# Attention joints, x's homes, a two-product K times V and both ends of the feed-forward, on one core

## Chip, cores, metric

One core of one Trainium2 chip runs the whole program as one launch. The metric is the device time in microseconds of that core, lower is better.

## What is computed

Three residual blocks on x of 4 x 1024 x 1024 (batch, token, channel): a linear attention with 32 heads of width 32, a decayed running mean over time with keys from x and values from a second input ("wkv"), and a feed-forward block on the best-scored half of the tokens of each batch.

```python
q = relu(heads(ln(x) @ Wq)); k = relu(heads(ln(x) @ Wk)); v = heads(ln(x) @ Wv)
vk  = einsum('bhen,bhdn->bhed', pad(v, one row of 1), k)
out = einsum('bhed,bhdn->bhen', vk, q)
x = x + (out[:, :, :-1] / (out[:, :, -1:] + EPS)) @ Wproj + b_proj
x = x + wkv(w, u, k=ln(x), v=ctx)          # a scan over the 1024 tokens
idx = top_k(ln(x) @ w_r + b_r, 512)
h = gelu(ln(x)[idx] @ w1 + b1)
x = x.at[idx].add(h @ w2 + b2)
```

## The kernel before

Everything is float32 in effect: each operand of a large product is split into a high and a low part (type fp32r), and `product3` (L56 to L60) issues three matmuls: high by high (L58), high by low (L59) and low by high (L60), into one bank of PSUM. ScalarE makes the high parts, VectorE subtracts to make the low ones.

`attention_phase` (L63) takes the four batches one after the other. In batch b, TensorE's program is:
- Eight groups g of 128 channels. Each goes over the eight token tiles t: `k_and_v` (L970) makes K and V of the tile, 24 products of 256 columns; two steps later `k_times_v` (L985) adds the tile to the head matrices, three products of 130 columns (128 of V, and a column of ones for the denominator). Group 0 also transposes the normalized x tile two steps ahead (`turn_xa`, L936, transposes L946); ScalarE's `high_xt` and VectorE's `low_xt` (L426) split the result. x's tiles come through two buffers `xa`; VectorE does statistics and norm (`stats_a`, `norm_a`, L412 to L421), POOL the power of -1/2 (`deviation_a`, L696).
- Sixteen queries u (`query`, L998), each followed by `numerator_denominator` of the one before (L1014). VectorE's `attend` (L448) forms the quotient, `low_o` (L459, L461) the low part of a row tile of it for the projection.
- Sixteen `project` steps (L1033), with `turn_k` (transposes of the next block's keys), `add_x1` (L467), `norm_x1` on VectorE and `deviation_x1` (L700) on POOL for the finished row tiles.

Beside this the engines do the wkv block and the token choice of batch 0 in small portions: 16 units, eight rows, scores, rank, order (POOL's indirect stores, L713), gather. Their places are written as ticks, `TICKS = 112` to a batch: one for each pass of `k_and_v`, one for each query, two for each projection step. The order on each queue is written out by hand; semaphores carry the dependences. SP issues nearly all loads and stores, in its own program order.

`wkv_ffn_phase` (L1103) then runs `up` (L1704) and `down` (L1714) for the four batches, 128 places to a batch, with the wkv block of batches 1 to 3 beside them. `add` (L1568) sums the halves, and `scatter_rows` (L1357) writes the rows with four indirect stores. At its start SP loads constants and weights, VectorE turns the tokens' numbers to integers (L1651), `norm(0, 0)` (L1635) feeds the first transposes (L1746).

## Time and profile before

| what | value |
|---|---|
| median of three runs | 3351.45 us (3342.51 to 3353.43) |
| profiled execution | 3344.48 us, its span 3342.7 us |
| TensorE busy | 95% of the span, 17,408 matmuls |
| VectorE, ScalarE, POOL busy | 56%, 29%, 13% |
| mean granted clock of TensorE | 0.976 of full speed |

The attention takes the span up to about 1782 us, the feed-forward the rest. "Released by" names the engine or transfer whose event ended a wait. The clock column gives the mean of a stretch, where the two levels are 1.2 GHz (0.5) and 2.4 GHz (1). In rows of the timeline the number in brackets is the idle time just before.

### The profile page before, as it was taken

How to read it: one execution, taken by the hardware profiler on the slowest of the kernel's cores; microseconds unless marked ns; L12 is line 12 of the kernel's file. 1: busy time of each engine (PE TensorE's matmuls, PEld its weight loads, DVE VectorE, ACT ScalarE, POOL GpSimd, SP SyncE). 2: the span in 40 equal slices, each digit the busy share in tenths (PEclk: the TensorE clock that was granted, in tenths of full speed). 3: DMA queues.
4: the chain of work that ended last, by engine and by line, in shares of the span. 5: the costliest groups of instructions: out<-in, count | busy, mean ns of one | idle time of the engine just before them, and what ended most of it. 6: DMA issues, size and time to landing. Idle time of an engine off the chain costs nothing. (4 is left out here: it accounts for less than half of the span.)

```text
span 3342.7 us, 43509 instructions
## 1 busy us (share of the span) xinstructions
PE 3160.7 (95%) x17408; PEld 2750.3 (82%) x17408; DVE 1887.7 (56%) x2953; ACT 973.8 (29%) x1718; POOL 432.1 (13%) x254
## 2 busy tenths in 40 slices
PE   7999989999899999899995999989998999999998
PEld 6997789987799878899874787868876888778886
DVE  5226553367853578544755875687755886631111
ACT  3222223322233222322113553245512554111110
POOL 3333221200222102112110000100001000010000
PEclk9999999999999999999997999989999999999999
DMA  6766647664476554677536667856685766865552
GB/s 255 279 249 245 207 169 271 237 227 178 158 268 238 207 212 150 226 297 277 202 132 227 224 237 258 312 209 226 243 320 200 257 236 242 302 227 191 198 190 101
DMA packets 222999, 759.08 MB, mean 227 GB/s; under 512 B 18128, under 2 KB 116688, under 8 KB 171216
## 3 DMA queue, kind: packets, MB, share of 16 engines
q1 hardware_dynamic: 146640, 693.36, 56.1%
q10 hardware_dynamic: 70528, 46.15, 4.3%
q0 software_dynamic: 5632, 16.80, 1.3%
q8 instruction: 139, 2.28, 0.3%
q14 instruction: 60, 0.49, 0.0%
HBM read 580.05 MB, written 188.78 MB: 230 GB/s over the span
## 5 line engine op out<-in xcount | busy, mean ns | idle before, releaser
L58 PE MATMUL att_ps<-att_w,att_act_hi 128*128 128x256 f32 x2048 | 596.6, 291 | 0.0
L59 PE MATMUL att_ps<-att_w,att_act_hi 128*128 128x256 f32 x2048 | 582.1, 284 | 0.0
L60 PE MATMUL att_ps<-att_w,att_act_lo 128*128 128x256 f32 x2048 | 582.0, 284 | 0.0
L58 PE MATMUL mix_o_ps<-mix_down_w,mix_h_hi 128*128 128x512 f32 x1024 | 410.7, 401 | 45.5 <-issue 24.3
L58 PE MATMUL att_ps<-att_act_hi,att_w 128*128 128x512 f32 x1024 | 407.9, 398 | 21.3 <-issue 17.6
L58 PE MATMUL mix_hy_ps<-mix_xT_hi,mix_up_w 128*128 128x512 f32 x1024 | 402.4, 393 | 8.3 <-DVE mix_xT_lo L1639 8.3
L59 PE MATMUL mix_o_ps<-mix_down_w,mix_h_hi 128*128 128x512 f32 x1024 | 404.9, 395 | 0.0
L60 PE MATMUL mix_o_ps<-mix_down_w,mix_h_lo 128*128 128x512 f32 x1024 | 404.8, 395 | 0.0
L60 PE MATMUL att_ps<-att_act_hi,att_w 128*128 128x512 f32 x1024 | 403.0, 394 | 0.0
L59 PE MATMUL att_ps<-att_act_lo,att_w 128*128 128x512 f32 x1024 | 402.0, 393 | 0.0
L60 PE MATMUL mix_hy_ps<-mix_xT_hi,mix_up_w 128*128 128x512 f32 x1024 | 399.8, 390 | 0.0
L59 PE MATMUL mix_hy_ps<-mix_xT_lo,mix_up_w 128*128 128x512 f32 x1024 | 399.4, 390 | 0.0
L58 PEld LDWEIGHTS att_ps<-att_w,att_act_hi 128*128 128x128 f32 x2048 | 395.8, 193 | 0.0
L59 PEld LDWEIGHTS att_ps<-att_w,att_act_hi 128*128 128x128 f32 x2048 | 395.8, 193 | 0.0
L60 PEld LDWEIGHTS att_ps<-att_w,att_act_lo 128*128 128x128 f32 x2048 | 394.5, 193 | 0.0
L433 DVE SCALAR_TENSOR_TENSOR attk_kv_lo<-att_ps,attk_kv_hi 128x128 fp32r<-128x128 f32 x256 | 74.2, 290 | 455.7 <-ACT attk_kv_hi L806 455.7
L1389 ACT ACTIVATE mix_h<-mix_hy_ps,mix_b 128x512 f32<-128x512 f32 x128 | 88.3, 690 | 782.1 <-PE mix_hy_ps L60 773.5
L58 PEld LDWEIGHTS mix_o_ps<-mix_down_w,mix_h_hi 128*128 128x128 f32 x1024 | 196.2, 192 | 90.0 <-issue 39.6
L1573 DVE TENSOR_TENSOR mix_h_lo<-mix_h,mix_h_hi 128x512 fp32r<-128x512 f32 x128 | 88.4, 691 | 319.9 <-ACT mix_h_hi L1393 319.9
L58 PEld LDWEIGHTS att_ps<-att_act_hi,att_w 128*128 128x128 f32 x1024 | 194.5, 190 | 64.1 <-issue 22.2
L455 DVE RECIPROCAL att_rden<-att_rden 128x512 f32<-128x512 f32 x64 | 214.5, 3352 | 44.5 <-ACT att_rden L826 44.5
L1568 DVE TENSOR_TENSOR mix_acc<-mix_o_ps,mix_acc 128x512 f32<-128x512 f32 x224 | 151.3, 688 | 152.0 <-PE mix_o_ps L60 151.8
(198 smaller groups left out, 5035.8 us busy)
## 6 DMA issues: line engine op xcount, KB each, us to landing
mix_up_w<-w_split SPq DMA_DIRECT2D x128, 1024.0 KB, 5.2
mix_down_w<-w_split SPq DMA_DIRECT2D x64, 2048.0 KB, 7.8
att_w<-w_att SPq DMA_DIRECT2D x52, 2048.0 KB, 7.9
w_split<-attk_stage_pair SPq DMA_DIRECT2D x64, 1024.0 KB, 4.8
attk_stage_raw<-w_ffn SPq DMA_DIRECT2D x64, 512.0 KB, 9.0
w_att<-att_w SPq DMA_DIRECT2D x12, 2048.0 KB, 11.8
att_xa<-x SPq DMA_DIRECT2D x32, 512.0 KB, 4.2
both_x<-w_kvqp SPq DMA_DIRECT2D x16, 1024.0 KB, 7.7
```

The costliest lines, as they stand in the source:

```text
L58: pe.matmul(out, w_hi, x_hi, start=start, stop=False)
L59: pe.matmul(out, w_hi, x_lo, start=False, stop=False)
L60: return pe.matmul(out, w_lo, x_hi, start=False, stop=stop)
L433: dve.scalar_tensor_tensor(kv_lo[:, t, 0:P], bank[:, 0:P], 0.0, kv_hi[:, t, 0:P].bitcast(F32), ALU.max, ALU.subtract)
L455: dve.reciprocal(rden[:], rden[:]).then_inc(den_turned, 1)
L1389: act.activation(h[:, f % 2, :], hy_ps[:, N % 3, :], ACT.Gelu_apprx_tanh, bias=b1[:, N % 32:N % 32 + 1]).then_inc(h_ready, 1)
L1568: dve.tensor_tensor(acc[:, t, cols], o_ps[:, t, :], acc[:, t, cols], ALU.add).then_inc(added, 1)
L1573: dve.tensor_tensor(h_lo[:, f, :], h[:, f % 2, :], h_hi[:, f, :].bitcast(F32), ALU.subtract).then_inc(h_lo_ready, 1)
```

## The change

K times V becomes two products: the high part of K against the high and low V side by side (260 columns from one tile `kv` of both), and low K against high V; VectorE adds the two halves in `head_blocks`. `project(b, 0)` is moved ahead of `numerator_denominator(15)`, and the first two `low_o` two queries earlier. x gets four homes; three tiles are normalized during the projection before; in group 0 `low_xt` of the next tile goes ahead of the statistics of a later one, and wkv's ticks skip that group (`TICKS = 104`). At the start the identity has its own semaphore, and VectorE makes the first low part of the weights. In the feed-forward the constants are waited for at later places, and the last `down` goes in another order, with each row tile stored as it is done.

```diff
-TICKS = 112
+TICKS = 104
...
-            kv_hi = kk.sb("kv_hi", [P, TT, 258], F32R)
-            kv_lo = kk.sb("kv_lo", [P, TT, 258], F32R)
+            kv = kk.sb("kv", [P, 2, TT, 258], F32R)
+            kv_hi, kv_lo = kv[:, 0], kv[:, 1]
...
+            early.sb("under_q_hi", [P, C])
+            xa_third = early.sb("xa_third", [P, C])
...
+        x_homes = (xa_pair[:, 0, :], xa_pair[:, 1, :], xa_third[:], x_tok[:, 0, :])
...
-        UNIT_AT = [TICKS + 12 + 14 * U for U in range(UNITS)]
+        UNIT_AT = [TICKS + 4 + 14 * U for U in range(UNITS)]
...
         def kv_tick(b, g, t):
-            return b * TICKS + g * TT + t
+            return b * TICKS + (g - 1) * TT + t if g else -1
 
         def q_tick(b, u):
-            return b * TICKS + 64 + u
+            return b * TICKS + 56 + u
 
         def p_ticks(b, i):
-            return (b * TICKS + 80 + 2 * i, b * TICKS + 81 + 2 * i)
+            return (b * TICKS + 72 + 2 * i, b * TICKS + 73 + 2 * i)
+        HOME = (0, 1, 2, 0, 1, 3, 0, 1)
...
             def load_xa(b, t):
-                n = b * 8 + t
-                if n >= 2:
-                    sp.wait_ge(tr_done, n - 1)
-                sp.dma_start(xa[:, t % 2, :], x[b * T + t * P:b * T + (t + 1) * P, :]).then_inc(xa_in[t % 2], 16)
+                if t in (3, 4, 6, 7):
+                    sp.wait_ge(tr_done, b * 8 + t - 2)
+                elif b and t < 2:
+                    sp.wait_ge(tr_done, b * 8 - 1 + t)
+                elif b and t == 2:
+                    sp.wait_ge(nd_done, b * 16)
+                elif b:
+                    sp.wait_ge(x1_stored[0], b * 4 * 16)
+                    sp.wait_ge(xn_ready, b * 8 - 1)
+                sp.dma_start(xa(t), x[b * T + t * P:b * T + (t + 1) * P, :]).then_inc(xa_in[HOME[t]], 16)
...
+            load_xa(0, 0)
+            sp.dma_start(ident[:], ident_in).then_inc(ident_in_place, 16)
+            load_xa(0, 1)
             load_raw(0)
-            sp.dma_start(ident[:], ident_in).then_inc(const_in, 16)
+            load_xa(0, 2)
+            load_raw(1)
+            load_xa(0, 3)
...
-                        if g == 0 and t + 2 < TT:
-                            load_xa(b, t + 2)
+                        if g == 0 and t < 2:
+                            load_xa(b, t + 4)
+                        if g == 0 and t in (2, 3):
+                            load_xa(b, t + 4)
...
+                        if b and g == 0 and t == 0:
+                            store_x1(b - 1, 6)
                         if b and g == 0 and t == 2:
-                            store_x1(b - 1, 6)
...
-                    if i in (4, 6) and b + 1 < B:
+                    if i in (4, 6, 8) and b + 1 < B:
                         load_xa(b + 1, i // 2 - 2)
+                    if i == 14 and b + 1 < B:
+                        load_xa(b + 1, 3)
...
+                dve.tensor_copy(kvb[:, 0:P], vk[:, 130:258]).then_inc(kvb_step, 1)
+                dve.tensor_tensor(kvb[:, 0:P], vk[:, 0:P], kvb[:, 0:P], ALU.add).then_inc(kvb_step, 1)
+                dve.tensor_tensor(kvb[:, 0:P], kvb[:, 0:P], mask[:], ALU.mult).then_inc(kvb_made, 1)
...
-            dve.wait_ge(const_in, 112)
+            dve.wait_ge(w_hi_ready, 1)
+            dve.tensor_tensor(w[:, 0, 1, :], w_raw[:, 0, :], w[:, 0, 0, :].bitcast(F32), ALU.subtract).then_inc(w_lo_ready, 1)
+            low_xt(0, 0)
+            stats_a(0, 2)
+            norm_a(0, 2)
...
+                dve.memset(kv_hi[:, 0:3, 256:258].bitcast(F32), 1.0).then_inc(ones_set, 1)
...
-                        if g == 0 and (t >= 1 or b == 0):
-                            low_xt(b, t)
                         if t:
                             low_kv(b, g, t - 1)
                         elif g:
                             low_kv(b, g - 1, TT - 1)
                         if b and g == 0 and t == 0:
                             add_x1(b - 1, 7)
-                        if g == 0 and t + 2 < TT:
-                            stats_a(b, t + 2)
-                            norm_a(b, t + 2)
+                        if g == 0 and t == 2:
+                            dve.wait_ge(tr_done, b * 8 + 3)
+                            dve.memset(kv_hi[:, 3:TT, 256:258].bitcast(F32), 1.0).then_inc(ones_set, 1)
+                            stats_a(b, t + 3)
+                        if g == 0 and t + 1 < TT:
+                            low_xt(b, t + 1)
+                        if g == 0 and t == 0:
+                            stats_a(b, 3)
+                        if g == 0 and t <= 4:
+                            norm_a(b, t + 3)
...
-                    if u == 15:
-                        low_o(b, 0)
+                    if u >= 14:
+                        low_o(b, u - 14)
-                low_o(b, 1)
...
+                        if i in (8, 10, 12):
                             stats_a(b + 1, i // 2 - 4)
-                        if i in (9, 11):
+                        if i in (9, 11, 13):
                             norm_a(b + 1, i // 2 - 4)
...
-            deviation_a(0, 0)
-            low_w(0)
-            deviation_a(0, 1)
+            for t in range(3):
+                deviation_a(0, t)
+            pool.wait_ge(w_lo_ready, 1)
             low_w(1)
...
-            act.wait_ge(start_set, 3)
...
-                        if g == 0 and (t >= 1 or b == 0):
-                            high_xt(b, t)
+                        if g == 0 and t + 1 < TT:
+                            high_xt(b, t + 1)
...
-                    if u == 15:
-                        high_o(b, 0)
+                    if u >= 14:
+                        high_o(b, u - 14)
-                high_o(b, 1)
...
-                mm = product3(pe, ps[:, 4 + g % 2, 0:130], kv_hi[:, t, 0:P], kv_lo[:, t, 0:P],
-                              kv_hi[:, t, P:258], kv_lo[:, t, P:258], t == 0, t == TT - 1)
+                both = ps[:, 4 + g % 2, 0:260].rearrange("p (a n) -> p a n", a=2)
+                if t == 0:
+                    pe.matmul(both, kv_hi[:, t, 0:P], kv[:, :, t, P:258], start=True, stop=False)
+                mm = pe.matmul(ps[:, 4 + g % 2, 0:130], kv_lo[:, t, 0:P], kv_hi[:, t, P:258], start=False, stop=False)
+                if t:
+                    mm = pe.matmul(both, kv_hi[:, t, 0:P], kv[:, :, t, P:258], start=False, stop=t == TT - 1)
                 mm.then_inc(vk_done if t == TT - 1 else kv_free, 1)
...
-                    pe.wait_ge(q_lo_ready, b * 16 + 16)
+                    last = max(u for u in range(UNITS) if (b * 64 + 64 + u) % 3 == h)
+                    pe.wait_ge(q_lo_ready, b * 16 + last + 1)
...
-            pe.wait_ge(const_in, 112)
+            pe.wait_ge(ident_in_place, 16)
...
+                project(b, 0)
                 numerator_denominator(b, 15)
-                    project(b, i)
+                    if i:
+                        project(b, i)
...
+        LAST_ORDER = ((0, 0), (0, 1), (0, 2), (1, 0), (1, 1), (1, 2), (0, 3), (1, 3))
+            load_up(0)
             sp.dma_start(w_col[:], w_in).then_inc(const_in, 16)
             sp.dma_start(u_col[:], u_in).then_inc(const_in, 16)
-            load_up(0)
-            load_up(1)
+            sp.dma_start(b1[:], b1_in).then_inc(b1_in_place, 16)
             for s in range(2):
                 load_k(16 + s)
                 load_v(16 + s)
-            sp.dma_start(tok[:], tok_in).then_inc(const_in, 16)
-            sp.dma_start(b_r[:], br_in.rearrange("(a n) -> a n", a=1).to_broadcast([P, 1])).then_inc(const_in, 16)
-            sp.dma_start(w_r[:], wr_in.rearrange("(a n) -> a n", a=1).to_broadcast([P, C])).then_inc(const_in, 16)
-            sp.dma_start(tie[:], tie_in).then_inc(const_in, 16)
-            sp.dma_start(b1[:], b1_in).then_inc(const_in, 16)
-            sp.dma_start(b2[:], b2_in.rearrange("(a n) -> a n", a=1).to_broadcast([P, C])).then_inc(const_in, 16)
-            for N in range(2, 4):
-                load_up(N)
-            for c in range(2):
-                load_down(0, c)
+            load_up(1)
+            sp.dma_start(tok[:], tok_in).then_inc(late_in, 16)
+            sp.dma_start(b_r[:], br_in.rearrange("(a n) -> a n", a=1).to_broadcast([P, 1])).then_inc(late_in, 16)
+            load_up(2)
+            load_down(0, 0)
+            sp.dma_start(b2[:], b2_in.rearrange("(a n) -> a n", a=1).to_broadcast([P, C])).then_inc(late_in, 16)
+            load_up(3)
+            sp.dma_start(w_r[:], wr_in.rearrange("(a n) -> a n", a=1).to_broadcast([P, C])).then_inc(late_in, 16)
+            sp.dma_start(tie[:], tie_in).then_inc(late_in, 16)
+            load_down(0, 1)
...
-                pool.wait_ge(added, (b + 1) * CH * 8)
+                if b < B - 1:
+                    pool.wait_ge(added, (b + 1) * CH * 8)
+                    if b == B - 1:
+                        pool.wait_ge(added, (B * CH - 1) * 8 + LAST_ORDER.index((1, t)) + 1)
                     pool.indirect_dma_start(out, bass.IndirectOffsetOnAxis(mine[:, b % 2, t:t + 1], 0), acc[:, t, :], None).then_inc(rows_stored, 16)
...
-            act.wait_ge(const_in, 128)
             for place in range(FIRST, LAST):
+                if place == FIRST + 6:
+                    act.wait_ge(const_in, 32)
+                    act.wait_ge(b1_in_place, 16)
...
-            dve.wait_ge(const_in, 128)
-            for a in range(1, B):
-                dve.tensor_scalar(tok_i[:, a, :], tok[:], float(a * T), None, ALU.add).then_inc(start_set, 1)
-            dve.tensor_tensor(wu_col[:], w_col[:], u_col[:], ALU.add).then_inc(start_set, 1)
-            dve.wait_ge(start_set, 7)
+                if place == FIRST + 2:
+                    dve.wait_ge(const_in, 32)
...
+                if place == 1:
+                    dve.wait_ge(late_in, 80)
...
-                    if r == 11:
+                    if r == 11 and number < B * CH - 1:
                         down(number, 0, 3, (0, 1, 2, 3))
-                    if r >= 12:
+                    if r >= 12 and number < B * CH - 1:
                         down(number, 1, r - 12, (0, 1, 2, 3))
+                    if r >= 11 and number == B * CH - 1:
+                        c, t = ((1, 0), (1, 1), (1, 2), (0, 3), (1, 3))[r - 11]
+                        down(number, c, t, (0, 1, 2, 3))
```

Three places in the orders of the engines. **TensorE, the joint of batch 3's queries and its projection.** `att_q_hi` products are numerator_denominator's, `att_w` ones the projection's. Before:

```order
L58 MATMUL att_ps<-att_q_hi,att_kvb_hi 128x512 [waits att_o_done,att_q_lo_ready]
L59 MATMUL att_ps<-att_q_lo,att_kvb_hi 128x512
...
L60 MATMUL att_ps<-att_q_hi,att_kvb_lo 128x512
L58 MATMUL att_ps<-att_act_hi,att_w 128x512 [waits att_q_lo_ready,att_os_lo_ready,att_wp_in0]
L59 MATMUL att_ps<-att_act_lo,att_w 128x512
```

After:

```order
L59 MATMUL att_ps<-att_act_lo,att_w 128x512
L60 MATMUL att_ps<-att_act_hi,att_w 128x512
L58 MATMUL att_ps<-att_q_hi,att_kvb_hi 128x512 [waits att_o_done,att_q_lo_ready]
...
L60 MATMUL att_ps<-att_q_hi,att_kvb_lo 128x512
L58 MATMUL att_ps<-att_act_hi,att_w 128x512 [waits att_o_done,att_os_lo_ready,att_wp_in0]
```

The 24 products of `project(0)` now stand ahead of the last six of numerator_denominator; those are followed by `project(1)`.

**VectorE, group 0 of batch 2**, from the end of the statistics of the batch before (`att_b_var`) on. `att_a_stats` to `att_xa` are a tile's statistics and norm, `both_x` and `both_extra` wkv's, `att_act_lo` is low_xt. Before:

```order
L474 TENSOR_SCALAR att_b_var<-att_b_mv 128x1 [waits att_b_step]
L412 BN_STATS att_a_stats<-att_xa 128x6 [waits att_xa_in0]
...
L421 TENSOR_SCALAR att_xa<-att_xa,att_a_mv,att_a_rstd 128x1024 [waits att_a_rstd_ready]
L497 TENSOR_SCALAR both_x<-both_x,att_wu_col 128x512 [waits both_y_ready,both_gapped]
L501 MEMSET both_extra 128x1
L426 TENSOR_TENSOR att_act_lo<-att_ps,att_act_hi 128x8x128 [waits att_xt_hi]
```

After:

```order
L510 TENSOR_SCALAR att_b_var<-att_b_mv 128x1 [waits att_b_step]
L458 TENSOR_TENSOR att_act_lo<-att_ps,att_act_hi 128x8x128 [waits att_xt_hi]
L444 BN_STATS att_a_stats<-att_xa 128x6 [waits att_xa_in0]
...
L453 TENSOR_SCALAR att_xa<-att_xa,att_a_mv,att_a_rstd 128x1024 [waits att_a_rstd_ready]
L465 SCALAR_TENSOR_TENSOR attk_kv<-att_ps,attk_kv 128x128 [waits att_kv_hi_ready]
```

low_xt has moved ahead of a tile's statistics and norm, and wkv's operations are gone from here.

**POOL, batch 3, from the scores on.** `att_s_rstd` belongs to the scores, `order` are the indirect stores, `att_b_rstd` is deviation_x1. Before:

```order
L709 TENSOR_TENSOR att_s_rstd<-att_s_var,att_minus_half 128x8 [waits both_s_var_ready]
L704 TENSOR_TENSOR att_x_tok<-att_x_tok,att_bias 128x1024 [waits att_x_in0]
L704 TENSOR_TENSOR att_x_tok<-att_x_tok,att_bias 128x1024 [waits att_x_in1]
L713 DMA order<-att_tok_i,att_rank_i 1024x1 [waits both_order_ready]
L713 DMA order<-att_tok_i,att_rank_i 1024x1 x7
L721 DMA both_x<-out,both_mine 128x1024 [waits both_filled,both_ranked,both_first_stored,both_chosen_in]
```

After:

```order
L756 TENSOR_TENSOR att_s_rstd<-att_s_var,att_minus_half 128x8 [waits both_s_var_ready]
L760 DMA order<-att_tok_i,att_rank_i 1024x1 [waits both_order_ready]
L760 DMA order<-att_tok_i,att_rank_i 1024x1 x7
L747 TENSOR_TENSOR att_b_rstd<-att_b_var,att_minus_half 128x1 [waits att_b_var_ready] x2
L768 DMA both_x<-out,both_mine 128x1024 [waits both_filled,both_ranked,both_first_stored,both_chosen_in]
```

The additions of the bias, which are at the third and fifth query, now come before the scores, and the order's stores stand directly ahead of the first two deviation_x1 of the projection.

## Rows read from the trace of the kernel before

**Rows 1.** The page's first part: busy us, share of the span, instructions.

```profile
PE 3160.7 (95%) x17408; PEld 2750.3 (82%) x17408; DVE 1887.7 (56%) x2953; ACT 973.8 (29%) x1718; POOL 432.1 (13%) x254
```

**Rows 2.** Waits of the whole span: engine line, releaser: us in total, times, longest.

```profile
PE att_ps L946 <- DVE att_act_lo L426: 43.4, 21, 7.8
PE att_ps L58 <- issue: 17.6, 4, 4.4
```

**Rows 3.** Timeline of TensorE and its weight loads: start us, us, engine, line, operation.

```profile
82.66 0.28 PE L60 MATMUL att_ps<-att_w,att_act_lo 128*128 128x256 f32 x1
82.78 0.22 PE L58 MATMUL att_ps<-attk_kv_hi 128*128 128x130 f32 x1
...
83.23 0.28 PE L59 MATMUL att_ps<-att_w,att_act_hi 128*128 128x256 f32 x1
...
82.67 0.19 PEld L58 LDWEIGHTS att_ps<-attk_kv_hi 128*128 128x128 f32 x1
82.78 0.19 PEld L59 LDWEIGHTS att_ps<-attk_kv_lo,attk_kv_hi 128*128 128x128 f32 x1
...
83.00 0.19 PEld L58 LDWEIGHTS att_ps<-att_w,att_act_hi 128*128 128x128 f32 x1
```

**Rows 4.** Batch 3's joint; last, a window: us, PE, PEld, DVE, ACT, POOL, clock, DMA, GB/s.

```profile
1679.55 1.22 DVE L461 TENSOR_TENSOR att_w<-att_o,att_w 128x1024 fp32r<-128x1024 f32 x1
...
1680.87 0.76 PE L58 MATMUL att_ps<-att_act_hi,att_w 128*128 128x512 f32 x1 [4.41 <-issue]
...
1679.00:1687.00 8.00, 6.13 (x16) 4.84 (x17) 7.97 (x8) 1.63 (x2) 0.00 (x0) 0.57 0.97 345
```

**Rows 5.** TensorE's waits in group 0 of batches 1, 2, 3; a window of batch 2.

```profile
PE att_ps L946 <- DVE att_act_lo L426: 9.2, 5, 3.7
...
PE att_ps L946 <- DVE att_act_lo L426: 11.2, 5, 5.7
...
PE att_ps L946 <- DVE att_act_lo L426: 11.4, 5, 5.7
...
901.00:909.00 8.00, 5.77 (x30) 5.80 (x31) 5.97 (x12) 2.17 (x3) 0.55 (x1) 0.57 0.33 84
```

**Rows 6.** Timeline of VectorE, group 0 of batch 2.

```profile
898.36 1.28 DVE L412 BATCH_NORM_STATS2 att_a_stats<-att_xa 128x6 f32<-128x512 f32 x2
...
901.86 1.22 DVE L426 TENSOR_TENSOR att_act_lo<-att_ps,att_act_hi 128x1024 fp32r<-128x1024 f32 x1
```

**Rows 7.** Timeline of the kernel's start.

```profile
13.18 1.97 PE L946 MATMUL att_ps<-both_ident,att_xa 128*128 128x128 f32 x8 [13.18 <-DMA att_b_r<-b_r]
15.29 4.49 POOL L682 TENSOR_TENSOR att_w<-both_x,att_w 128x2048 fp32r<-128x2048 f32 x1
15.35 4.97 DVE L421 TENSOR_SCALAR att_xa<-att_xa,att_a_mv,att_a_rstd 128x1024 f32<-128x1024 f32 x1 [6.14 <-POOL att_a_rstd L696]
...
22.96 1.94 PE L946 MATMUL att_ps<-both_ident,att_xa 128*128 128x128 f32 x8 [7.82 <-DVE att_act_lo L426]
```

**Rows 8.** Timeline of the feed-forward's start.

```profile
1804.43 0.32 DVE L1651 TENSOR_SCALAR mix_tok_i<-mix_tok 128x8 int32<-128x8 f32 x3 [16.04 <-DMA mix_b<-b]
...
1805.81 1.94 PE L1746 MATMUL mix_hy_ps<-both_ident,mix_xn 128*128 128x128 f32 x8 [23.84 <-DVE mix_xn L1635]
```

**Rows 9.** POOL's and SP's timelines, batch 3; issues: KB each, us to landing.

```profile
1605.19 1.17 POOL L713 DMA_INDIRECT order<-att_tok_i,att_rank_i  x1 [14.79 <-DVE att_rank_i L589]
...
1614.24 0.96 POOL L713 DMA_INDIRECT order<-att_tok_i,att_rank_i  x1 [0.31 <-issue]
...
1676.08 2.72 SPq L252 DMA_DIRECT2D att_act_lo<-w_att  x1
...
att_act_lo<-w_att SPq DMA_DIRECT2D x12, 1024.0 KB, 10.6
```

**Rows 10.** Timeline of POOL at the end: the last four indirect stores, first and last.

```profile
3330.38 0.95 POOL L1357 DMA_INDIRECT out<-mix_acc,both_mine  x1 [342.59 <-DVE mix_acc L1568]
...
3334.15 0.95 POOL L1357 DMA_INDIRECT out<-mix_acc,both_mine  x1 [0.30 <-issue]
```

More of the change, by code:

```diff
@@ L119, in attention_phase @@
             kk = Tools(nc, kv_only, "attk")
[L120 to L121 removed]
+            kv = kk.sb("kv", [P, 2, TT, 258], F32R)
+            kv_hi, kv_lo = kv[:, 0], kv[:, 1]
             stage_raw = kk.sb("stage_raw", [P, 2, C])
             stage_pair = kk.sb("stage_pair", [P, 2, 2, C], F32R)
+        with ExitStack() as before_queries:
+            early = Tools(nc, before_queries, "attx")
+            early.sb("under_q_hi", [P, C])
+            xa_third = early.sb("xa_third", [P, C])
         q_hi = m.sb("q_hi", [P, 2, HALF], F32R)
@@ L132, in attention_phase @@
         const_in, side_in, half_set, start_set = m.sem("const_in"), m.sem("side_in"), m.sem("half_set"), m.sem("start_set")
-        xa_in = [m.sem(f"xa_in{s}") for s in range(2)]
+        ident_in_place = m.sem("ident_in_place")
+        xa_in = [m.sem(f"xa_in{s}") for s in range(4)]
         a_step, a_var_ready, a_rstd_ready, xa_ready = m.sem("a_step"), m.sem("a_var_ready"), m.sem("a_rstd_ready"), m.sem("xa_ready")
@@ L178, in kv_tick, with xa, xa_loaded @@
         def kv_tick(b, g, t):
-            return b * TICKS + g * TT + t
+            return b * TICKS + (g - 1) * TT + t if g else -1
         def q_tick(b, u):
-            return b * TICKS + 64 + u
+            return b * TICKS + 56 + u
         def p_ticks(b, i):
-            return (b * TICKS + 80 + 2 * i, b * TICKS + 81 + 2 * i)
+            return (b * TICKS + 72 + 2 * i, b * TICKS + 73 + 2 * i)
         def project_tile(i):
             return i // 4 * 2 + i % 2, i // 2 % 2
+        HOME = (0, 1, 2, 0, 1, 3, 0, 1)
+        LOADS = [sum(h == s for h in HOME) for s in range(4)]
+        def xa(t):
+            return x_homes[HOME[t]]
+        def xa_loaded(b, t):
+            return b * LOADS[HOME[t]] + sum(HOME[e] == HOME[t] for e in range(t + 1))
         def slot(b, i):
@@ L616, in _ @@
                     for t in range(TT):
+                        if b == 0 and g == 0 and t == 5:
+                            dve.wait_ge(const_in, 96)
+                            dve.tensor_tensor(wu_col[:], w_col[:], wu_col[:], ALU.add).then_inc(start_set, 1)
+                            dve.tensor_copy(tok_i[:], tok[:]).then_inc(start_set, 1)
+                            dve.wait_ge(start_set, 3)
                         if b == 1 and g == 0 and t == 7:
@@ L738, in _ @@
                             deviation_x1(b - 1, 7)
-                        if g == 0 and t + 2 < TT:
-                            deviation_a(b, t + 2)
+                        if g == 0 and t <= 4:
+                            deviation_a(b, t + 3)
                         if b == 0 and g and t == 3:
@@ L749, in _ @@
                         low_w(9 + u // 2)
+                    if b == 0 and u == 0:
+                        pool.wait_ge(const_in, 96)
+                        pool.wait_ge(start_set, 3)
                     if u in (2, 4):
@@ L762, in _ @@
                         add_bias(b, i // 4 * 2 + i % 4 - 2)
-                    if b + 1 < B and i in (8, 10):
+                    if b + 1 < B and i in (8, 10, 12):
                         deviation_a(b + 1, i // 2 - 4)
@@ L797, in high_kv @@
                 act.wait_ge(kv_main, n + 1)
+                if g == 0 and t == 3:
+                    act.wait_ge(tr_done, b * 8 + 3)
                 if g == 0:
@@ L898, in _ @@
                 for u in range(UNITS):
+                    if b == 0 and u == 0:
+                        act.wait_ge(start_set, 3)
                     if u == 1:
@@ L945, in turn_xa @@
                 for c in range(KT):
-                    mm = pe.transpose(turn_ps[:, c // 4, c % 4 * P:c % 4 * P + P], xa[:, t % 2, c * P:(c + 1) * P], ident[:])
+                    mm = pe.transpose(turn_ps[:, c // 4, c % 4 * P:c % 4 * P + P], xa(t)[:, c * P:(c + 1) * P], ident[:])
                 mm.then_inc(tr_done, 1)
@@ L1360, in _ @@
             pool.wait_ge(half_set, 1)
-            pool.wait_ge(start_set, 7)
             for place in range(FIRST, LAST):
+                if place == 2:
+                    pool.wait_ge(start_set, 7)
                 if place > 2 and place % BATCH == 2:
@@ L1557, in add @@
             def add(D):
-                b, n, c, t = D // 64, D // 8 % CH, D // 4 % 2, D % 4
+                b, n = D // 64, D // 8 % CH
+                c, t = LAST_ORDER[D % 8] if D // 8 == B * CH - 1 else (D // 4 % 2, D % 4)
                 cols = slice(c * HALF, (c + 1) * HALF)
@@ L1714, in down @@
             def down(number, c, t, tiles):
-                D = number * 8 + c * 4 + t
+                D = number * 8 + (LAST_ORDER.index((c, t)) if number == B * CH - 1 else c * 4 + t)
                 pe.wait_ge(down_in[c], (number + 1) * 16)
-                if D >= 4:
-                    pe.wait_ge(added, D - 3)
+                if number == B * CH - 1 and c == 1:
+                    pe.wait_ge(added, number * 8 + LAST_ORDER.index((0, t)) + 1)
+                elif number or c:
+                    pe.wait_ge(added, number * 8 + c * 4 + t - 3)
                 for f in tiles:
```

44 lines of the change are left out of this document (23 added, 21 removed).

## The prediction

> **What bounds the kernel now.** The page's first part comes first: TensorE is busy for 95% of 3342.7 us and VectorE for 56% [rows 1]. The kernel is bound by the stream of matmuls, and only two things can shorten it: fewer or shorter matmuls, and less time in which TensorE stands still or runs slowly. So the second view is the waits of TensorE, summed by releaser: 43.4 us for the transposes L946 behind low_xt, and four stalls of 4.4 us each ahead of a 128x512 product for which no releaser is found [rows 2]. Then come the timelines around each of these places, and last the granted clock: after each of these stalls it reads about 0.57 over 8 us [rows 4, 5]. Of the two levels, 2.4 and 1.2 GHz, that is 1.2 GHz for 2 × 0.43 × 8 = 6.9 us. So a stall costs its own length and then some work at half speed.
>
> The profiled execution took 3344.48 us, 1.8 over its span, and is 7 us under the median of the three runs. The sum is made against 3344.5.
>
> **1. K times V, −26.** In the timeline of TensorE a pass of three 130-column products delays the next group: from the start of the first to the second 256-column product after it 0.45 us pass, of which one 256-column step (82.78 − 82.66 = 0.12) is the main product's, so the trio costs 0.33 [rows 3]. The weight loads show why: they follow one another by 0.11 us whatever they feed [rows 3], and 130 columns are done in less. Two products need two loads. The one of 260 columns has about the width of the 256-column ones and takes their 0.12, the other 0.11, so 0.23. There are 4 × 8 × 8 = 256 passes: 256 × 0.10 = 26 us, all on TensorE's path. Bounds: nothing, if columns set the pace after all; 28, if the 260 columns cost no more than a load. VectorE's two extra operations per group (32 groups, 128 columns each) are nearest the 0.29 us of the 128-column rows of L433, 19 us in all on an engine that idles 44% of the time; who waits is head_blocks_high and the next group's first product into that bank, a whole group later. Nothing.
>
> The Trainium skill has a rule against this part ("VectorE: DVE Perf Modes", the table in the section on the TRN2 errata): a matmul takes six cycles more than its columns, at 2.4 GHz. By it three products of 130 take 170 ns and 130 plus 260 take 168, an estimate from that page, and the part would gain nothing. The trio's 0.33 us in the trace [rows 3] disagrees.
>
> **2. The joint of queries and projection, −26.** Today TensorE ends numerator_denominator(15), and project(0) waits until VectorE has run attend(15) and low_o(1), which ends at 1680.77; TensorE starts at 1680.87 after 4.41 us idle [rows 4]. Four batches: 17.6 [rows 2]. Of the 6.9 us at half clock in the window 1679 to 1687 [rows 4] at most 1.9 lie ahead of 1680.87, so 5 us of work run at half speed and cost 2.5. With three joints like that and a milder one (1.7) it is 9.2. Now project(0), 24 products of 0.23 = 5.4 us, stands between numerator_denominator(14) and numerator_denominator(15) (the first piece of the order above), and low_o(0) and low_o(1) come ahead of it at the last two queries: attend(15) runs beside project(1). project(1) needs attend(14) alone. What is late next is project(2), which needs the second half of the projection's weights: issued at 1676.08, and such a load lands 10.6 us later [rows 9], at 1686.7, about when project(2) now wants it; I leave 1 us. 17.6 + 9.2 − 1 = 26. Bounds: 18 (the idle time alone) and 28.
>
> **3. The group that transposes x, −24.** In group 0 of batches 1 to 3 the transposes wait 9.2, 11.2 and 11.4 us for low_xt, 31.8 together, up to 5.7 at once [rows 5]. In batch 2, behind add_x1 and its statistics for the batch before, VectorE takes the statistics of another tile at 898.36, its norm and an operation of wkv, and low_xt only at 901.86 [rows 6]. The change puts low_xt(t+1) ahead of these statistics and this norm, has three tiles normalized in the projection before, and takes wkv's operations out of the group (second piece of the order). The first turn remains behind add_x1: low_xt comes 901.86 − 898.36 = 3.5 us earlier, so of the longest wait, 5.7, some 2.2 stay. For the other transposes I keep 2 us per batch of the 5 or so, since their chain (transpose, high, low) is as long as before. So 12.8 left, 19 gained. A stretch at 0.57 [rows 5] costs about 2.5 us as above; I take two of them back. −24. Bounds: −34 (all waits and their clock), −12 (half of it). Each queue that the loads move past: on SP x's fourth tile goes at the end of the projection, and tiles 5 and 6 behind x1's store. They are needed three steps later; a step is 24 products, 2.9 us. Wkv's operations now lie in groups 1 to 7, the same number to a pass as today, on an engine at 56%.
>
> **4. The start, −8.** The first transposes wait 13.18 us, until the last constant has landed [rows 7]; the identity with a flag of its own is loaded second and x's tile is normalized by then, so they start at about 7.7. But on POOL the pow of the third tile now is ahead of the weights' low part, and that part, 4.49 us on POOL, slows the norm beside it to 4.97 us [rows 7]; the second turn, which waits 7.82 us and starts at 22.96 [rows 7], moves less. I follow the chain to the third step at 22.8 against 28.85 for the same step now, plus 2 for shorter steps behind it. −8, bounds −5 and −10.
>
> **5. The feed-forward's start, −15.** VectorE's first operations there wait 16.04 us for the last of eight constants, until 1804.43 [rows 8], and everything to norm(0,0) and the transposes at 1805.81 (a wait of 23.84 [rows 8]) is behind them. Now the constants are waited for at later places and norm(0,0) begins when x2 is there, near 1789; the transposes and up(0) follow 15 us earlier. What is late next: up's weights, which the new order of SP's queue puts first (1 MB takes some 2.4 us behind another there). Bounds −11 and −16.5, the wait itself.
>
> **6. The end, −3.** The four scatters go at 3330.38 to 3334.15, 1.26 us apart, all behind the last addition [rows 10]. With three of the row tiles done earlier only one stands behind it: 3 × 1.26 = 3.8, less some 1 us in which the last product waits for the addition of its bank. Bounds −1 and −5.
>
> **7. The last batch's projection, +9.** With TICKS at 104, wkv's tail of batch 0 comes 16 ticks later in batch 3: the scores at the 14th query, the rank inside the projection, and the eight indirect stores of the order, which hold POOL from 1605.19 to 1615.20 (10 us) [rows 9], directly ahead of the first deviation_x1 (third piece of the order). That pow releases norm_x1(0), turn_k and the projections behind them: I take 3 us. VectorE's rank (eight operations of 1.3 us) delays add_x1 in the same place. SP waits for the score path before it issues the projection's second weights, some 2.7 us, so project(2) stalls about 4. Clock 2. Sum 9. Bounds: 0 (all of it hidden under projections of 5.4 us) and +15.
>
> **Sum:** −26 −26 −24 −8 −15 −3 +9 = −93, 3344.5 − 93 = 3251.5, or **3252**.
>
> **The rivals.**
> - *Columns pace the short products* (part 1 gains nothing): 3252 + 26 = 3278. For it: 3 × 130 and 130 + 260 are the same columns. Against: 0.33 us for 390 columns is far more than the 0.18 that 256-column steps give. 0.12. (By the Trainium skill's rule in part 1 it would come out so.)
> - *Group 0's waits stay*, since x's tiles 5 and 6 come late behind x1's store in SP's queue, or VectorE is the bound there: 3252 + 19 to 24, about 3273. 0.10.
> - *Batch 3's projection stalls more than once* behind POOL and the rank: +25 in the place of +9, 3268. 0.05.
> - *Slower:* the 260 columns are read as two stretches of 130 from two halves of a tile. No row has a moving operand in two stretches. Were it read at a fraction of the speed, the price per pair decides: all else saves 67 us, over 256 passes 0.26, so from 0.33 + 0.26 = 0.59 us a pair the kernel is slower. At 0.70 it is (0.70 − 0.33) × 256 = +95, and 95 − 67 = +28: 3372. The worst per column in the trace is half clock, 0.46 a pair, so 0.03.
> - *Nothing gained:* the waits only move to the next producer. 0.02.
> My forecast has what is left, 0.68.
>
> **Range.** All best ends together are −28 −28 −34 −10 −16.5 −5 + 0 = −121.5, 3223; that is the low end. The high end takes in the columns rival and the 7 us by which the median of before stands over the profiled execution: 3252 + 26 + 7 = 3285. A measurement of this kernel can tell about 0.3% (10 us) from no change. Faster by more than that are all cases but the last two: 0.95; within it 0.02, slower 0.03.
>
> **What would show it.** Part 1: 0.23 us from the pair's first product to where the next group's steps resume, and 17,408 − 256 = 17,152 matmuls. Part 2: no idle row ahead of project(0) and no half clock after it. Part 3: the group-0 waits for low_xt sum to some 13 us. Part 5: the feed-forward's first transposes near 1716 (1805.8 less the 75 us of parts 1 to 4 and 7, less 15). Part 7: idle TensorE near project(2) and project(5) of batch 3 only. A pair above 0.33 us, a stall at a joint, or a wait for x's tiles would make the prediction wrong.

## The result and the profile after

The changed kernel takes 3265.58 us (median of 5 runs, 3260.93 to 3270.99) where the kernel before takes 3343.74 in runs beside it: ratio 0.9762, 95% interval 0.9748 to 0.9776, about 79 us less. The forecast was 3252, with a range of 3223 to 3285. The profiled execution took 3260.93 us, its span is 3258.8, and TensorE has 17,152 matmuls in it. The sum of the prediction is set against this execution and the one of before, 83.6 us apart.

Where the time went is read from marks that both traces have: the start of one and the same product of TensorE (us from the span's start). The joint is from numerator_denominator(14) to project(5); up(0) and up(3) are the first products of the feed-forward's first and fourth group of 24.

| from one mark to the next | before | after | gained |
|---|---|---|---|
| span's start to batch 0's first product | 24.55 | 17.33 | 7.2 |
| groups 1 to 7, sum of batches 0 to 3 | 721.6 | 699.3 | 22.3 |
| group 0, sum of batches 1 to 3 | 136.9 | 105.6 | 31.3 |
| joint, the 469th to the 601st 512-column product: batch 0 | 37.9 | 38.8 | -0.8 |
| the same, batches 1, 2, 3 | 114.9 | 102.0 | 12.9 |
| rest of the projection, batch 1 / 2 / 3 | 67.2 / 67.2 / 64.3 | 67.9 / 71.3 / 64.3 | -0.7 / -4.1 / 0.0 |
| attention's last product to up(0) | 44.0 | 28.3 | 15.7 |
| up(0) to up(3) | 18.4 | 28.8 | -10.4 |
| up(3) to the end of the feed-forward's batch 0; batch 1 | 367.1; 400.1 | 362.7; 395.3 | 4.4; 4.8 |
| last product to the span's end | 13.7 | 9.4 | 4.3 |

The stages that are not listed lose 3 us together. The pair of products in TensorE's timeline of the changed kernel (start us, us):

```profile
75.14 0.28 PE L60 MATMUL att_ps<-att_w,att_act_lo 128*128 128x256 f32 x1
75.26 0.22 PE L1050 MATMUL att_ps<-attk_kv 128*128 128x130 f32 x1
75.32 0.33 PE L1052 MATMUL att_ps<-attk_kv 128*128 128x260 f32 x1
75.49 0.28 PE L58 MATMUL att_ps<-att_w,att_act_hi 128*128 128x256 f32 x1
75.61 0.28 PE L59 MATMUL att_ps<-att_w,att_act_hi 128*128 128x256 f32 x1
```

From the pair's first product to the 256-column step that follows are 75.49 − 75.26 = 0.23 us. That is the forecast sum of 0.11 and 0.12, so the operand in two stretches shows no price of its own. In group 0 TensorE's waits for low_xt, which were 9.2, 11.2 and 11.4 us [rows 5], are now 9.5 together (batches 1, 2, 3):

```profile
PE att_ps L997 <- DVE att_act_lo L458: 3.0, 2, 2.3
...
PE att_ps L997 <- DVE att_act_lo L458: 3.2, 3, 2.2
...
PE att_ps L997 <- DVE att_act_lo L458: 3.3, 3, 2.3
```

At the start the first two transposes, at 13.18 and 22.96 before [rows 7], come 5.4 and 7.2 us earlier. POOL's low part and VectorE's norm beside it are as slow as before, 0.07 us apart in start, but the norm is now the third tile's:

```profile
7.77 1.94 PE L997 MATMUL att_ps<-both_ident,att_xa 128*128 128x128 f32 x8 [7.77 <-DVE att_xa L453]
...
15.74 1.94 PE L997 MATMUL att_ps<-both_ident,att_xa 128*128 128x128 f32 x8 [6.03 <-DVE att_act_lo L458]
...
17.81 4.56 POOL L729 TENSOR_TENSOR att_w<-both_x,att_w 128x2048 fp32r<-128x2048 f32 x1
17.88 5.04 DVE L453 TENSOR_SCALAR attx_xa_third<-attx_xa_third,att_a_mv,att_a_rstd 128x1024 f32<-128x1024 f32 x1 [0.66 <-POOL att_a_rstd L743]
```

The joints have no idle row ahead of project(0) any more [rows 4], but two of the four have a new one ahead of project(2). TensorE's waits there, batch 0 and batch 3, and the 8 us around each, at a mean clock of 0.68 and 0.57:

```profile
PE att_ps L58 <- POOL att_act_lo L733: 6.2, 1, 6.2
...
PE att_ps L58 <- DMA att_act_lo<-w_att: 4.0, 1, 4.0
...
355.00:363.00 8.00, 5.82 (x19) 4.73 (x20) 0.00 (x0) 0.00 (x0) 2.13 (x1) 0.68 0.17 59
...
1622.00:1630.00 8.00, 5.24 (x12) 4.13 (x13) 7.79 (x13) 0.00 (x0) 0.00 (x0) 0.57 0.23 80
```

Batch 0 has no stored weights of the projection yet. ScalarE and POOL make the second half in place, behind the last denominator (L876):

```profile
345.52 0.69 ACT L876 ACTIVATE att_rden<-att_ps,att_eps 128x512 f32<-128x512 f32 x1 [5.24 <-PE att_ps L60]
346.11 3.71 ACT L829 ACTIVATE att_act_hi<-both_x 128x2048 fp32r<-128x2048 f32 x2
...
348.10 9.04 POOL L733 TENSOR_TENSOR att_act_lo<-both_x,att_act_hi 128x2048 fp32r<-128x2048 f32 x2 [43.53 <-ACT att_act_hi L829]
```

In batch 3 SP sends the scores ahead of the four loads:

```profile
1607.81 0.32 SPq L344 DMA_DIRECT2D score<-att_score  x1
1609.21 0.32 SPq L347 DMA_DIRECT2D both_x<-score  x1
1609.63 0.39 SPq L269 DMA_DIRECT2D att_act_hi<-w_att  x1
...
1614.10 2.63 SPq L269 DMA_DIRECT2D att_act_lo<-w_att  x1
```

Late in batch 2's projection an operation of wkv waits for ScalarE, and low_xt of the next batch stands behind it on VectorE, behind that low_xt TensorE's turn_k (2.7 us), and the next 8 us are run at a mean clock of 0.79:

```profile
1276.04 0.69 DVE L543 TENSOR_TENSOR both_x<-both_x 128x512 f32<-128x512 f32 x1 [3.67 <-ACT both_x L907]
1276.65 1.22 DVE L458 TENSOR_TENSOR att_act_lo<-att_ps,att_act_hi 128x1024 fp32r<-128x1024 f32 x1
...
PE att_ps L1012 <- DVE att_act_lo L458: 2.7, 1, 2.7
...
1278.00:1286.00 8.00, 7.99 (x33) 6.71 (x34) 7.23 (x10) 1.02 (x1) 2.90 (x2) 0.79 0.23 69
```

At the feed-forward's start the wait of 16.04 us [rows 8] is gone. In its place, from 36 us after the attention's last product on, VectorE waits for wkv's third k, which SP issued at 1738.84 behind weights and tables. TensorE's transposes of wkv's y (L1809) wait as well; the profile finds no releaser for that ("issue"), and run 6 shows that it falls with VectorE's wait. SP, VectorE, and the wait:

```profile
1738.84 4.34 SPq L1306 DMA_DIRECT2D mix_k<-kT  x2
...
1753.69 1.23 DVE L1549 TENSOR_TENSOR_SCAN both_extra<-mix_w_col,mix_k 128x512 f32<-128x512 f32 x1 [8.21 <-DMA mix_k<-kT]
...
PE mix_hy_ps L1809 <- issue: 7.3, 1, 7.3
```

At the end the four scatters [rows 10] start as their rows are done, first and last:

```profile
3239.32 0.95 POOL L1423 DMA_INDIRECT out<-mix_acc,both_mine  x1 [332.21 <-DVE mix_acc L1638]
...
3250.80 0.95 POOL L1423 DMA_INDIRECT out<-mix_acc,both_mine  x1 [5.58 <-DVE mix_acc L1638]
```

### The profile page after: what moved, and what is told of

Read it like the earlier page. It is cut to its first block and busy times, and to the rows that moved or that the text cites. A ratio compares the mean times of both kernels' runs of the same rounds, so it can differ in the third digit from the quotient of the medians.

```text
span 3258.8 us, 43077 instructions
## 1 busy us (share of the span) xinstructions
PE 3127.5 (96%) x17152; PEld 2716.6 (83%) x17152; DVE 1902.3 (58%) x3022; ACT 974.0 (30%) x1718; POOL 427.9 (13%) x253
## 5 line engine op out<-in xcount | busy, mean ns | idle before, releaser
L58 PE MATMUL att_ps<-att_w,att_act_hi 128*128 128x256 f32 x2048 | 584.8, 286 | 0.0
L59 PE MATMUL att_ps<-att_w,att_act_hi 128*128 128x256 f32 x2048 | 579.7, 283 | 0.0
L465 DVE SCALAR_TENSOR_TENSOR attk_kv<-att_ps,attk_kv 128x128 fp32r<-128x128 f32 x256 | 74.2, 290 | 417.9 <-ACT attk_kv L856 417.5
```

The costliest lines, as they stand in the source:

```text
L58: pe.matmul(out, w_hi, x_hi, start=start, stop=False)
L59: pe.matmul(out, w_hi, x_lo, start=False, stop=False)
L465: dve.scalar_tensor_tensor(kv_lo[:, t, 0:P], bank[:, 0:P], 0.0, kv_hi[:, t, 0:P].bitcast(F32), ALU.max, ALU.subtract)
```

## The experiments

Ratios are to the kernel before in runs on the same chip; the changed kernel's is 0.9762. Stage lengths are those of the marks above, each run's one profile against the changed kernel's.

**1. K times V in two products, and nothing else.** The kernel before with the common tile, the addition in `head_blocks` and

```diff
-                mm = product3(pe, ps[:, 4 + g % 2, 0:130], kv_hi[:, t, 0:P], kv_lo[:, t, 0:P],
-                              kv_hi[:, t, P:258], kv_lo[:, t, P:258], t == 0, t == TT - 1)
...
+                mm = pe.matmul(ps[:, 4 + g % 2, 0:130], kv_lo[:, t, 0:P], kv_hi[:, t, P:258], start=False, stop=False)
+                if t:
+                    mm = pe.matmul(both, kv_hi[:, t, 0:P], kv[:, :, t, P:258], start=False, stop=t == TT - 1)
```

> The kernel before with K times V in two products alone (one tile for both parts, VectorE adds the halves); nothing else is changed. If weight loads pace the short products, as the prediction has it: each of 256 passes falls from 0.33 to 0.23 us, the profiled time by 25 to 26 us, from 3344.5 to about 3319. If columns pace them: within 2 us of 3344.5. If the moving operand in two stretches is read slowly: slower than 3344.5, with a pair above 0.33 us.

Measured: 3319.85 beside 3341.30, ratio 0.9933 (0.9916 to 0.9949), 22 us less (17 to 28). A group without other waits takes 24.79 us from its first product to the next group's in place of 25.62, so 0.83 / 8 = 0.10 a pass. Groups 1 to 7 are shorter by 5.7, 5.6 and 5.6 us in batches 0 to 2, but by 0.3 in batch 3, where TensorE waits 2.9 us in one of them for VectorE's low part (`low_kv`). The number of products, not their columns, paces the short ones; the rival by columns falls.

**2. Three products in the changed kernel.** The same edit the other way round.

> The changed kernel with three products of 130 columns again, all else as changed. If part 1 is worth the same beside the other parts: +25 us, from 3260.9 to about 3286. If the other parts make up for it, because a later wait absorbs the time (in batch 0 and 3 at the third projection step, in group 0 behind VectorE): less than +20.

Measured: 3291.48, ratio 0.9847 (0.983 to 0.9863), 26 us over the changed kernel's 3265.58. No later wait took any of it up.

**3. project(0) behind numerator_denominator(15).**

```diff
-                project(b, 0)
                 numerator_denominator(b, 15)
+                project(b, 0)
```

> The changed kernel with project(0) behind numerator_denominator(15) again; low_o(0) and low_o(1) stay at the last two queries. Theory: the old stall came from low_o(0) and low_o(1) in VectorE's queue behind attend(15), so the early low_o does nearly all of it; the numerator waits about 0.9 us for the last q_lo, four times, and the time rises by 2 to 4 us, to about 3264. Rival: project(0) has to fill the time in which attend(15) runs; then the joints stall again by some 4 us each and the time rises by 12 us or more, to 3273 or above.

Measured: 3262.93, ratio 0.9761 (0.9741 to 0.978): no difference. No wait of 4.4 us comes back; batch 0's joint even has 4.1 us behind POOL's low parts, not 6.2:

```profile
PE att_ps L58 <- POOL att_act_lo L733: 4.1, 1, 4.1
```

The rise of 2 to 4 us did not come; a wait for the last q_lo is 0.5 us in batch 1. Beside the early low_o, moving project(0) earned nothing. Whether it would have cured the joints without the early low_o no run shows.

**4. The whole joint as before.** Also, with ScalarE's high_o moved back in the same way,

```diff
-                    if u >= 14:
-                        low_o(b, u - 14)
+                    if u == 15:
+                        low_o(b, 0)
                     side(q_tick(b, u))
                 attend(b, 15)
+                low_o(b, 1)
```

> The changed kernel with the whole joint as before: project(0) behind numerator_denominator(15), low_o(0) and high_o(0) at the last query, low_o(1) and high_o(1) behind attend(15). Theory, from the two traces: the joint gained 5.5 us in batch 1 and 7.3 in batch 2, but nothing in batches 0 and 3, where project(2) now waits for the second half of the projection's weights (6.2 us for POOL's low part in batch 0, 4.0 us for the load in batch 3). So undoing it costs 12 to 14 us, to about 3274, and these two waits are gone. Rival, the prediction's size: it costs 22 to 26 us, to 3283 or more.

Measured: 3276.5, ratio 0.9807 (0.9791 to 0.9823), 11 us over the changed kernel. Each of the four joints has its old wait again:

```profile
PE att_ps L58 <- issue: 4.4, 1, 4.4
```

By stages it costs 5.5 us in batch 1, 5.9 in batch 2, and −0.9 and −0.2 in batches 0 and 3: there the old wait only covers the new one. With run 3: the early low_o is enough to cure the joint, and as long as project(2) waits in batches 0 and 3 it can show in two batches alone.

**5. Batch 0: high parts ahead of the last denominator.**

```diff
-                denominator(b, 15)
                 if b == 0:
                     high_wp(2)
-                if b == 0:
                     high_wp(3)
+                denominator(b, 15)
```

> The changed kernel; in batch 0 ScalarE makes the high parts of the projection's last two weight tiles ahead of the last denominator, not behind it. Theory: batch 0's project(2) waits 6.2 us because POOL's 9.0 us of low parts start only behind that denominator; with the high parts some 6 us earlier the wait falls below 1 us and the half clock behind it goes too: 6 to 8 us less up to batch 1's first group, about 3254. Rival: the low parts, 9.0 us on POOL, or the raw tiles' loads are late in themselves; then the wait stays above 4 us and the time within 2 us.

Measured: 3262.28, ratio 0.9753 (0.9736 to 0.9769). The wait falls to 2.4 us, between the theory's 1 and the rival's 4, and the joint is 3.6 us shorter, half of what was expected; the whole is not clear of the changed kernel. In the one profile the feed-forward's batch 1 is 5.9 us longer (see run 12).

**6. The feed-forward's loads later.** load_down(0, 1), w_r and the tie table move from ahead of the loop to

```diff
+                if place == 0:
+                    load_down(0, 1)
+                    sp.dma_start(w_r[:], wr_in.rearrange("(a n) -> a n", a=1).to_broadcast([P, C])).then_inc(rows_in, 16)
+                    sp.dma_start(tie[:], tie_in).then_inc(rows_in, 16)
```

and VectorE's wait for the two small constants stands behind norm and low part of its place.

> The changed kernel; in the feed-forward's start the second down tile, w_r and the tie table (3 MB) are issued behind wkv's third unit, not ahead of it, and VectorE waits for the small constants behind the norm and the low part of its place. Theory: of the 15.7 us gained at the first product of up some 7 are lost again, since wkv's third k load, queued behind 5 MB, takes 14.8 us to land, VectorE waits 8.2 us for it in order, and the transposes of wkv's y on TensorE wait 7.3 us behind that; now the wait for k falls below 2 us, that of the transposes below 3, and the wait of norm tiles by some 3: 6 to 10 us less, about 3253. Rival: the loss is not in the load but in wkv's chain itself, which now has less time ahead of the feed-forward; then the transposes still wait 6 us or more.

Measured: 3257.49, ratio 0.9733 (0.9718 to 0.9748), 8 us less. VectorE's wait for k is 1.6 us in place of 8.21 (waits of VectorE, this run):

```profile
DVE both_extra L1550 <- DMA mix_k<-kT: 1.6, 1, 1.6
```

up(0) to up(3) is 8.75 us shorter. The transposes of y wait 1.4 and 3.1 us in place of 7.3 and 1.0. The rival, 6 us or more of the first wait left, falls: the loss was in the load.

**7. Scores behind the projection's weights.**

```diff
-        ORDER_AT = RANK_AT + 5
+        ORDER_AT = RANK_AT + 8
...
-                if tick == SCORE_AT + 1:
+                if tick == SCORE_AT + 3:
                     sp.wait_ge(score_step, 2)
```

> The changed kernel; SP sends the scores of batch 0's choice behind the projection's second weights, and POOL's order stands three ticks later, behind the first two deviation_x1. Theory: project(2) of batch 3 waits 4.0 us only because the weights are issued 3.3 us late behind the score path; the wait falls to 1 us or less, and with the clock it is 4 to 6 us less, about 3256. Rival: the load's 10.6 us are too long anyway, or the rank, later by the same time, holds add_x1: then a wait of 3 us or more stands at project(2) or at the transposes behind norm_x1, and the time is within 2 us.

Measured: 3267.97, ratio 0.9778 (0.9762 to 0.9793): no gain. The rival held. The 4.0 us at project(2) are gone, but the scores now land behind 4 MB of weights, the rank starts 3.8 us later, and add_x1 stands behind the rank on VectorE (VectorE's timeline, then TensorE's waits):

```profile
1623.80 1.28 DVE L621 SCALAR_TENSOR_TENSOR both_x<-both_x,att_score,both_extra 128x1024 f32<-128x1024 f32 x1 [4.24 <-DMA both_x<-score]
...
PE att_ps L58 <- DVE att_x_tok L503: 5.9, 2, 5.5
```

**8. wkv in group 0 again.** The changed kernel with the five lines of ticks as before (TICKS = 112, UNIT_AT, kv_tick, q_tick, p_ticks).

> The changed kernel with wkv's ticks as before (112 to a batch, group 0 included); x's homes, the early norms and the order of low_xt stay. If the order of low_xt and the early norms do most of group 0's gain of 29 us: group 0 of batches 1 to 3 is 3 to 8 us slower in sum, and batch 3's wait of 4 us at project(2) goes, since the scores come 16 ticks earlier: within 5 us of 3260.9. If keeping wkv out is the larger part: 15 us or more back, 3273 or above after the 4 us.

Measured: 3259.63, ratio 0.9753 (0.9737 to 0.9769). The first theory held: group 0 costs only 1.2 us more in batch 2 and 2.6 in batch 3 (and batch 2's joint 1.8). The projections gain more than that: 3.5 us in batch 2, where low_xt no longer meets wkv's chain, and 7.0 in batch 3's joint, where the wait of 4.0 us at project(2) and the slow clock behind it are gone. In group 0 of batch 2 the transposes wait 4.3 us here, 3.2 with wkv kept out:

```profile
PE att_ps L997 <- DVE att_act_lo L458: 4.3, 4, 2.2
```

**9. The feed-forward's start as before.** Its orders of loads and its waits for all eight constants are put back.

> The changed kernel with the feed-forward's start as before: all eight constants are waited for ahead of the first norm, weights and constants in the old order on SP's queue. Theory: the new start gained 15.7 us at the first product of up, and all but 8 to 9 are lost again within the first 40 us by the waits of wkv's y: so 8 to 9 us more, about 3270. Rival, the prediction's size: 14 to 16 us more, about 3276.

Measured: 3276.13, ratio 0.98 (0.9783 to 0.9816), 10.5 us over the changed kernel. up(0) comes 15.7 us later after the attention's end, and 9.8 of it are made good by up(3). The 10.5 us lie between the two, nearer the theory's 8 to 9 than the prediction's 14 to 16.

**10. Runs 5, 6 and 7 together.**

> The changed kernel with the three edits of the runs beside it together: high parts first, loads later, scores behind the weights. They lie in different stages (batch 0's joint, the feed-forward's start, batch 3's joint), so their gains add: 16 to 22 us, about 3241. Rival: a gain in the attention is lost again at the feed-forward's start, which waits for its loads: then less than 12 us.

Measured: 3261.18, ratio 0.9756 (0.9743 to 0.9769). Not 3241, and the rival's number without its reason: up(3) keeps 9.1 us. Batch 0's joint keeps 3.6. Run 7's edit costs more here: batch 3's joint and the rest of its projection are 6.8 us longer than in the changed kernel, 1.7 in run 7. Why it costs more beside the other two stays open.

**11. Runs 5, 6 and 8 together.**

> The changed kernel with ScalarE's high parts first (batch 0's joint), the feed-forward's loads later, and wkv's ticks as before (112, group 0 included). By the stage lengths of the three runs apart: 3.6 us in batch 0's joint, 9 at the third tile of up, and 6 over batches 2 and 3 (their projections 3.5 and 7.0 less, group 0 and a joint 5 more): 15 to 19 us under the changed kernel's 3265.6, about 3249. Rival: what the attention gains is lost at the feed-forward's loads, as in the run with all three edits together: above 3256.

Measured: 3243.93 (3242.97 to 3248.19, 5 runs), ratio 0.9695 (0.9677 to 0.9713). This beats both kernels: 22 us under the changed one, more than the stages' 15 to 19. Its gains lie where they were in the runs apart: 3.6 us in batch 0's joint, 3.4 and 7.3 in the projections of batches 2 and 3 (with their joints' 1.8 and group 0's 6.7 against it), 9.5 at up(3).

**12. The changed kernel once more.**

> The changed kernel itself, once more. Theory: the 4.8 us that the feed-forward's second batch gained in the first profile belong to that execution, since the gather's transfer, for which VectorE waits there, landed early; now the wait of the second product behind VectorE's low part in that batch is 10 to 12 us, not 7.0, and the other stages repeat within 1 us. Rival: they belong to the change: 7 us again.

Measured: 3265.81, ratio 0.9761 (0.974 to 0.9783). The wait in the feed-forward's batch 1, the first profile and then this one:

```profile
PE mix_o_ps L58 <- DVE mix_h_lo L1643: 8.6, 2, 7.0
...
PE mix_o_ps L58 <- DVE mix_h_lo L1643: 13.3, 2, 11.7
```

The theory held by half: in this profile that stage is 2.4 us longer with the same kernel, so half of the 4.8 us gained there in the table belong to the execution. VectorE waits for the gather there 6.5 us in the first profile and 11.1 in this one, but 9.2 in the kernel before, where the stage is 2.4 us longer still; that the gather alone moves it is not shown. The other stages repeat within some 2 us, not within 1.

## Why it came out so, step by step

**Part 1** (−26): right. 0.23 us a pair, as forecast; 26 us in run 2, 22 (17 to 28) in run 1. The step that decided was to price short products by the 0.11 us between weight loads and not by columns, and the trace had shown it. Each product has a load of its own here, so the runs do not tell the load from any other fixed price of a product. By the price in the Trainium skill's "VectorE: DVE Perf Modes" (section on the TRN2 errata), six cycles more than the columns at 2.4 GHz, the gain is an estimated 2 ns a pass. The 0.33 us of the trio and the 0.23 of the pair decide against it here.

**Part 2** (−26): the step that failed. "What is late next is project(2)" was named, and its time was then worked out from batch 3's SP queue alone, with 1 us left for all four batches. In batch 0 that half is made by ScalarE and POOL, 3.71 and 9.04 us behind the last denominator, and project(2) waits 6.2; batch 0 gained nothing. Over the four joints the table has 0.8 lost, 5.5, 7.3 and 0.1 gained, 12 in sum. Batch 3's 0.1 is two effects: with the ticks as before (run 8) its joint takes 31.3 us, 7.1 less than in the kernel before, and part 7's ticks take 7.0 of that back. So three joints gained about the 6.7 us each that the forecast comes to ((17.6 + 9.2) / 4), and the miss of part 2 itself is batch 0. Of its two causes the early low_o is enough (runs 3 and 4, batches 1 and 2), and project(0) as a filler added nothing to it.

**Part 3** (−24): right in kind, a little small: 31.3 less 2.4 for the 24 shorter passes is 28.9. The waits that stay are 9.5 us, not 12.8 (its terms, 2.2 and 2 us a batch, come to 12.6, and batch 1's longest wait was only 3.7). The waits gave 22.3, so some 6.6 are left for the clock, where 5 were forecast; in group 0 of batch 2 it reads 0.92 and 0.86 over the 8 us from 862 and from 870, where a window of the kernel before read 0.57 [rows 5]. Of its three causes, run 8 takes one away at 3.8 us; the new order with the early norms did the rest, which of the two was not tried.

**Part 4** (−8): 7.2 at the first product, some 6 in the end. The norm of the third tile slowed to 5.04 us beside POOL's low part, as said. The 2 us for shorter steps behind it did not come: batch 0's group 0 is 0.4 us longer than before, though its eight passes are shorter by 0.1 each.

**Part 5** (−15): the gain at up(0) was 15.7. The step that failed is "what is late next": up's weights were named and came in time, the k of wkv's third unit was not in the sum. Queued behind weights and tables it landed 14.8 us after its issue (1738.84 to 1753.66), and 10.4 us were lost again by up(3), of which the next group gave 2.2 back. The part is worth 10.5 us in the whole (run 9), and 8 more once the loads are mended (run 6).

**Part 6** (−3): 4.3 less the 1.1 us by which the last batch's feed-forward is longer, 3.2.

**Part 7** (+9): the wait at project(2) was 4.0 us as forecast, and with the slow clock behind it 7.0 (run 8), where 4 + 2 were set. The 3 us at turn_k and project(5) did not come: the first deviation_x1 did stand behind the order's stores, from 1638.2 to 1641.2, but turn_k behind it waited 0.3 us. In their place, and not foreseen, batch 2's projection lost 4.1 us: with all ticks shifted, wkv's chain met low_xt of the next batch (run 8 removes it). So the ticks of part 3's third cause cost more (10.5 us in run 8) than they bring (5.6 with batch 2's joint).

The rivals: columns and a slow operand in two stretches are excluded by run 1, no gain by the result; group 0's waits did not stay; the ticks cost batch 3's joint 7.0 us, not the 25 of the larger stall.

The median lies 13.6 us over the forecast, the profiled execution 8.9; the rest is the spread of executions. In the two profiles up(0) comes 82.2 us earlier, where parts 1 to 5 and 7 had 90: parts 2 and 7 gave some 7 us together and not 17, part 4 two less, part 3 five more. Behind up(0) the loss of 10.4 us is about made good by gains of 4.4 and 4.8 in the feed-forward's first two batches, of which 2.2 lie in the first group behind up(3) and 2.4 belong to the execution; the cause of the others is open. That the total came as near as it did is partly luck: part 3's surplus covers half of what part 2 missed.

## To carry to other kernels

Here a product of 130 columns took nearly as long as one of 256 (0.11 and 0.12 us), since each has a weight load of its own or another fixed price: join two that share their weights, and take the price from the spacing of the loads in the trace. Where a loop's first round prepares what later rounds load, work out the next-late step for each round apart, since a joint can be cured in two rounds of four and only re-covered in the others. A stall at a phase's start is worth its length only if what queues behind the moved work, here a small load behind weights and tables, is followed further than the first product.

## What the runs showed of the hardware

How long a small load takes to land depended here on what was issued ahead of it on the same queue: the same 256 KB of k landed 14.8 us after its issue behind weights that were landing up to 1753.05, and 3.0 us after its issue 18 us later in the same trace (1756.91 to 1759.93). With 3 MB moved behind it (run 6) it landed 8.2 us after its issue, and VectorE's wait for it fell from 8.21 to 1.6 us.

A moving operand in two stretches of 130 columns cost no more than the forecast for 260 in one: from the pair's first product to the next step are 0.23 us, 0.33 for three products of 130.
